# One-hots of the edge stage moved from VectorE to ScalarE, value weighing moved one step later, sums one unit further behind

## The chip, the core and the metric

One NeuronCore of a Trainium2 chip. The metric is the time of one execution on the device in microseconds; lower is better. Before the change three executions took 5720.52, 5721.61 and 5729.41 us, median 5721.61 us.

## What is computed

One graph layer over 12,500 nodes with 256 features and 212,500 edges (each edge drawn twice and one loop per node, sorted by target). `h` is the rectified layer norm of `x`. Then:

```python
xn = layernorm(h) * ln_w + ln_b
w_phys = (silu(rbf @ w1 + b1) @ w2 + b2) * cutoff[:, None]
msg_phys = xn[col] * w_phys
Q, K, V = heads(xn @ wq + bq), heads(xn @ wk + bk), heads(xn @ wv + bv)
scores = sum(Q[row] * K[col], axis=-1) / sqrt(HD) * cutoff[:, None]
attn = softmax(scores, axis=1)                 # over the 8 heads of an edge
combined = msg_phys + gate * (attn[..., None] * V[col]).reshape(-1, H)
aggr = segment_sum(combined, row, n)
out = x + h + aggr @ wo + bo
```

## The kernel before

The program has three blocks, one after the other: `prep` (the edges are sorted into 98 buckets of 128 target nodes; filters, keys, values and queries are computed), `edges` (the edge stage, from about 2588 us to the last 130 us) and `finish` (the product with `wo`). The change lies in `edges`, apart from a padding of a table of bucket numbers.

The edge stage works on 880 **units** of 256 edges, each a tile of 128 partitions by 2 halves. A unit has a slot `k`, one of `DEPTH` = 8, in every ring of buffers. Every engine runs the same loop over units, eight to a turn of the loop, and the order on each is written out by hand; engines meet at semaphores that count units.

- **SyncE** loads the edge records of a unit (`rec`, L1010): 256 filter values, the cutoff, the place of the target in its bucket and the source's number. It does so once the unit eight earlier has been multiplied, weighed and made into one-hots.
- **GpSimd** issues two indirect DMAs per unit, one per half (L1029), that gather a row of keys, values and normed features (`kvx`, 768 floats) for each edge. The gather of unit v waits for `ag_done` to reach v - 7: the unit v - 8, which had the same slot, must have been summed. It is written five units ahead (`GATHER_AHEAD`).
- **VectorE** works in pairs of units, an even step and an odd step. `select` (L1191) makes the bf16 one-hots of two units, comparing a row of numbers with the edge's place. `query_key` (L1198) multiplies the queries in PSUM with the gathered keys. `physical` (L1203) multiplies filters and features for both units of the pair at once, so it waits for the gathers of both. `score`, `weigh` and `maximum` (L1210, L1215, L1220) reduce the products per head, scale them and find the largest; `invert`, `normalise` and `attend` (L1225, L1230, L1236) finish the softmax and weigh the values.
- **ScalarE** copies the transposed one-hots out of PSUM (`evacuate`, L1046, two units ahead), copies the one-hots to f32 (`widen`, L1052), computes four exponentials in odd steps (`exponent`, L1060), and in every step copies two buckets of sums to `aggr` (`keep`, L1070).
- **TensorE** in step u sums unit u - `LAG` with two matmuls of physical messages (L1131, here each f32 matmul shows as two) and two of values (L1134), transposes the one-hots of unit u + 3 (`turn`, L1103), fetches the queries of unit u + 2 by a matmul with a one-hot (`query`, L1111), and clears a PSUM bucket (`renew`, L1115). `LAG` is 3. In even steps it also loads bucket numbers into registers from two tables (L959), one load ahead of the sums and one between `turn` and `query`.

Three waits tie ScalarE and TensorE together. These lines say them: `turn` of unit u needs `ohT_ready` at u (unit u - 1 evacuated), `query` needs its own unit evacuated, and `renew` waits for `keep`:

```python
pe.wait_ge(s["onehot_ready"], u + 1)          # turn
pe.wait_ge(s["ohT_ready"], u)                 # turn, but the first
pe.wait_ge(s["ohT_ready"], u + 1)             # query
pool.wait_ge(s["ag_done"], u - (DEPTH - 1))   # gather of unit u
```

ScalarE evacuates unit u + 2 in its step u, as the first thing, behind whatever it did in step u - 1. In TensorE's step u the sums stand ahead of `turn`.

Of the kernel before, what the change touches and what calls it, by code (L numbers as in the profile page):

```python
# [9 lines left out]
ALU = mybir.AluOpType  # L10
ACT = mybir.ActivationFunctionType
AX_X = mybir.AxisListType.X

P = 128
# [46 lines left out]
DEPTH = 8  # L61
# [10 lines left out]
MDEPTH = 4  # L72
LAG = 3
QLAG = 2
# [838 lines left out]
def edges(nc, sem, recs, table, queries, ident, iota1, half_bucket, aggr):  # L913
# [5 lines left out]
    with ExitStack() as st:  # L919
# [3 lines left out]
        def ps(name, shape, dt=F32):  # L923
# [6 lines left out]
        iota_bf = sb("uiota_bf", [P, P], BF16)  # L930
        ohb = sb("uonehot_bf", [P, DEPTH, 2, P], BF16)
        ident_bf = sb("uident_bf", [P, P], BF16)
        oh = sb("uonehot", [P, DEPTH, 2, P])
# [9 lines left out]
        s = {n: sem("u_" + n) for n in (  # L943
            "zeroed", "narrow", "blank", "rec_waited", "onehot_ready", "widened", "turned", "ohT_ready", "qe_done",
            "qk_done", "phys_done", "scored", "weighted", "max_done", "exp_ready", "recip_done", "shared",
# [5 lines left out]
        TURNS = UNITS // DEPTH  # L951
        GATHER_AHEAD, SELECT_AHEAD, TURN_AHEAD, OUT_AHEAD, ASK_AHEAD = 5, 4, 3, 2, 2
        rec_v = recs.rearrange("(u j p) f -> u p j f", p=P, j=2)
# [42 lines left out]
        def _(sp):  # L996
# [8 lines left out]
            def unit(u, k, i, first, last):  # L1005
                if not first:
                    sp.wait_ge(s["phys_done"], u - (DEPTH - 1))
                    sp.wait_ge(s["weighted"], u - (DEPTH - 1))
                    sp.wait_ge(s["onehot_ready"], u - (DEPTH - 1))
                sp.dma_start(rec[:, k], rec_v[u] if isinstance(u, int) else rec_v[bass.ds(u, 1)].rearrange("a p j f -> p (a j) f")).then_inc(rec_in[k], 16)  # L1010
                if first and k == 2:
                    ask_first(0, q_first[0])
                if first and k == DEPTH - 2:
                    ask_first(1, q_first[1])
                if first and k == DEPTH - 1:
                    ask_first(QAHEAD, q_in)
# [24 lines left out]
        def _(act):  # L1041
            def evacuate(u, k, i, first):
# [3 lines left out]
                act.activation(ohT[:, k % 4], turn_ps[:, 0:2, :], ACT.Copy).then_inc(s["ohT_ready"], 1)  # L1046

            def widen(u, k, i, first):
                act.wait_ge(s["onehot_ready"], u + 1)
                if not first:  # L1050
                    act.wait_ge(s["ag_done"], u - (DEPTH - 1))
                act.activation(oh[:, k], ohb[:, k], ACT.Copy).then_inc(s["widened"], 1)  # L1052
# [19 lines left out]
            act.activation(half_asked[:], half_bucket[:, HPAD:HPAD + HALVES], ACT.Copy).then_inc(s["named"], 1)  # L1072
            bucket_of = [None] * 4
            for k in range(OUT_AHEAD):
                evacuate(k, k, 0, True)
                widen(k, k, 0, True)

            def unit(u, k, i, first, last):
# [4 lines left out]
                if k % 2:  # L1083
                    exponent(u, k, i, first)
                if not (first and k < LAG):
                    keep(u - LAG, bucket_of[k % 2 * 2])
# [10 lines left out]
        def _(pe):  # L1097
            def turn(u, k, i, first):
                pe.wait_ge(s["onehot_ready"], u + 1)
                if not (first and k == 0):  # L1100
# [79 lines left out]
        def _(dve):  # L1180
# [3 lines left out]

            def select(u, k, i, first):
                for n in range(2):
                    dve.wait_ge(rec_in[k + n], i * 16 + 16)
                if not first:
                    dve.wait_ge(s["widened"], u - (DEPTH - 2))
                    dve.wait_ge(s["turned"], u - (DEPTH - 2))  # L1190
                dve.tensor_tensor(pair(ohb, k), iota_bf[:].unsqueeze(1).to_broadcast([P, 4, P]),  # L1191
                                  pair(rec, k)[:, :, R_LOC:R_LOC + 1].to_broadcast([P, 4, P]), ALU.is_equal).then_inc(s["onehot_ready"], 2)

            def query_key(u, k, i, first):
# [37 lines left out]
            def attend(u, k, i, first):  # L1232
# [3 lines left out]
                dve.tensor_tensor(values, values, ex[:, q].unsqueeze(3).to_broadcast([P, 4, NH, HD]), ALU.mult).then_inc(s["av_done"], 2)  # L1236

            dve.tensor_copy(ident_bf[:], ident[:]).then_inc(s["narrow"], 1)
            dve.tensor_copy(iota_bf[:], iota1[:]).then_inc(s["narrow"], 1)
            for k in range(GATHER_AHEAD):  # L1240
                dve.memset(kvx[:, k], 0.0).then_inc(s["blank"], 1)
            dve.wait_ge(s["narrow"], 2)
            for k in range(0, SELECT_AHEAD, 2):
                select(k, k, 0, True)
            dve.memset(zeros_bf[:], 0.0).then_inc(s["zeroed"], 1)
# [4 lines left out]
            def unit(u, k, i, first, last):  # L1250
                query_key(u, k, i, first)
                if k % 2 == 0:
                    physical(u, k, i, first)
                    behind(invert, 1, u, k, i, first)
                    behind(normalise, 1, u, k, i, first)
                    behind(attend, 1, u, k, i, first)
                else:
                    score(u, k, i, first)
                    weigh(u, k, i, first)
                    maximum(u, k, i, first)  # L1260
                    ahead(select, SELECT_AHEAD - 1, u, k, i, first, last)
            turns(dve, unit)
# [153 lines left out]
```

## Time and profile before

| | us |
|---|---|
| median of three executions | 5721.61 |
| the profiled execution | 5727.87 |
| its span, first to last instruction | 5726.1 |
| TensorE busy / VectorE busy | 5242.1 (92%) / 4458.7 (78%) |
| ScalarE busy / GpSimd busy | 3117.6 (54%) / 4114.1 (72%) |
| mean granted TensorE clock, share of full speed | 0.987 |

Times below are microseconds from the start of the span. "Idle before, with an arrow" names what ended the idle time of an engine. A DMA's landing is the time from its issue to its last completion signal. TensorE's ends are modelled. The edge stage covers about half of the span, and its inner part repeats itself every pair of units.

### The profile page before, as it was taken

The page shows a single profiled execution, that of the slowest core. Times are in us where ns is not written, and L with a number is a line of the kernel's source. Part 1 is how long each engine was busy: PE and PEld are TensorE (multiplying, and loading weights), DVE is VectorE, ACT ScalarE, POOL GpSimd, SP SyncE. Part 2 cuts the span into 40 slices and gives each one's busy share as a digit, 9 for nine tenths or more (in the row PEclk, how much of TensorE's full clock was granted, in tenths as well). Part 3 has the DMA queues.
Part 4 walks back from the last instruction along what each step waited for, and adds up shares of the span by engine and source line. Part 5 has one row for each costly group of instructions (what it writes and reads, how often), then busy time and mean ns, then how long its engine had stood idle before and what let it go on. Part 6 is the DMA issues. An engine that isn't in the chain of part 4 may idle for free. (4 is left out here: it accounts for less than half of the span.)

```text
span 5726.1 us, 115218 instructions
## 1 busy us (share of the span) xinstructions
PE 5242.1 (92%) x24352; PEld 3838.2 (67%) x24353; DVE 4458.7 (78%) x7861; ACT 3117.6 (54%) x9962; POOL 4114.1 (72%) x3476
## 2 busy tenths in 40 slices
PE   3889999999999999996899999999999999999999
PEld 3556666666666666664666666666666666666667
DVE  8889976666655554226899999999999999999995
ACT  4546565666666666563455555555555555555553
POOL 1567777777777777675777777777777777777770
PEclk9989999999999999997999999999999999999999
DMA  6234354444444444438999999999999999999955
GB/s 196 90 109 150 121 169 165 156 134 157 165 155 142 150 166 159 142 125 299 312 307 303 305 308 304 303 305 303 308 305 306 307 307 304 304 306 306 308 185 180
DMA packets 584396, 1306.11 MB, mean 228 GB/s; under 512 B 81246, under 2 KB 384134, under 8 KB 582961
## 3 DMA queue, kind: packets, MB, share of 16 engines
q0 software_dynamic: 221536, 881.08, 44.2%
q1 hardware_dynamic: 311796, 345.48, 20.4%
q10 hardware_dynamic: 50850, 77.03, 3.7%
q8 instruction: 95, 1.56, 0.1%
q14 instruction: 119, 0.97, 0.1%
HBM read 1024.15 MB, written 324.38 MB: 236 GB/s over the span
## 5 line engine op out<-in xcount | busy, mean ns | idle before, releaser
L1029 POOL DMA_INDIRECT ukvx<-kvx_table,urec x1760 | 2302.3, 1308 | 705.0 <-issue 640.5
L339 POOL DMA_INDIRECT records<-rows,slot_i x1660 | 1743.9, 1051 | 682.8 <-issue 468.5
L694 PE MATMUL w_ps<-w2s,hid 128*128 128x256 f32 x6656 | 1553.9, 387 | 51.3 <-DVE rows L608 51.1
L694 PEld LDWEIGHTS w_ps<-w2s,hid 128*128 128x128 f32 x6656 | 1249.9, 193 | 375.3 <-issue 156.5
L608 DVE TENSOR_TENSOR rows<-w_ps,b2b 128x512 f32<-128x512 f32 x832 | 571.3, 687 | 744.1 <-PE w_ps L694 743.9
L1131 PE MATMUL ag_ps<-ukvx,uonehot 128*128 128x256 f32 x3520 | 987.3, 403 | 153.5 <-DVE ukvx L1203 78.2
L1111 PE MATMUL uq_ps<-aggr,uonehotT 128*128 x3520 | 974.9, 400 | 0.3 <-issue 0.3
L808 ACT ACTIVATE hid<-hid_ps,b1t 128x512 f32<-128x512 f32 x832 | 525.4, 682 | 820.9 <-PE hid_ps L683 806.2
L1134 PE MATMUL ag_ps<-ukvx,uonehot 128*128 128x256 f32 x3520 | 906.5, 380 | 1.0 <-DVE ukvx L1236 1.0
L1060 ACT ACTIVATE uexp<-uscores,umax 128x8 f32<-128x8 f32 x1760 | 507.5, 289 | 649.2 <-DVE umax L1220 649.1
L1131 PEld LDWEIGHTS ag_ps<-ukvx,uonehot 128*128 128x128 f32 x3520 | 600.1, 190 | 372.2 <-issue 273.9
L1046 ACT ACTIVATE uonehotT<-turn_ps 128x256 f32<-128x256 bf16 x880 | 328.6, 373 | 831.8 <-PE turn_ps L1103 826.7
L829 ACT ACTIVATE rows<-rows 128x256 f32<-128x256 f32 x1664 | 706.9, 504 | 66.5 <-DVE rows L608 66.3
L1134 PEld LDWEIGHTS ag_ps<-ukvx,uonehot 128*128 128x128 f32 x3520 | 670.9, 191 | 93.6 <-DVE ukvx L1236 1.8
L1111 PEld LDWEIGHTS uq_ps<-aggr,uonehotT 128*128 128x128 f32 x3520 | 601.1, 190 | 90.3 <-issue 0.6
L1198 DVE TENSOR_TENSOR ukvx<-uq_ps,ukvx 128x512 f32<-128x512 f32 x880 | 601.3, 683 | 0.5 <-PE uq_ps L1111 0.5
L1210 DVE TENSOR_REDUCE uscores<-ukvx 128x32 f32<-128x1024 f32 x440 | 536.7, 1220 | 50.5 <-DVE ukvx L1198 20.6
L1236 DVE TENSOR_TENSOR ukvx<-ukvx,uexp 128x1024 f32<-128x1024 f32 x440 | 539.2, 1225 | 45.7
L1203 DVE TENSOR_TENSOR ukvx<-urec,ukvx 128x1024 f32<-128x1024 f32 x440 | 534.6, 1215 | 11.3 <-DMA ukvx<-kvx_table,urec 11.1
L1070 ACT ACTIVATE aggr<-ag_ps x880 | 510.0, 580 | 2.7 <-ACT aggr L1070 1.6
L683 PE MATMUL hid_ps<-rT,w1d 64*128 64x512 f32 x1664 | 472.8, 645 | 26.7 <-ACT hid L808 20.6
L441 DVE TENSOR_TENSOR_SCAN cs_ps<-eq,run 128x512 f32<-128x512 bf16 (+1 forms) x396 | 405.8, 1025 | 28.4 <-DVE run L449 11.1
(174 smaller groups left out, 4629.6 us busy)
## 6 DMA issues: line engine op xcount, KB each, us to landing
urec<-records SPq DMA_DIRECT2D x880, 260.0 KB, 6.3
rbf_in<-in_edge_attr SPq DMA_DIRECT2D x207, 256.0 KB, 3.0
kvx_table<-kvx ACTq DMA_DIRECT2D x10, 3456.0 KB, 14.5
ukvx<-kvx_table,urec POOLq DMA_INDIRECT x1760, 5.9
records<-rows,slot_i POOLq DMA_INDIRECT x1661, 2.1
records<-kvx SPq DMA_DIRECT2D x1, 13000.0 KB
aggr<-query_table SPq DMA_DIRECT2D x7, 1792.0 KB, 20.1
fbase<-x_plus_h SPq DMA_DIRECT2D x14, 896.0 KB, 7.2
```

What stands on the lines that cost most here:

```text
L339: pool.indirect_dma_start(recs, bass.IndirectOffsetOnAxis(ap=slot_i[:, q, t:t + 1], axis=0), rows[:, q, t, :], None).then_inc(scattered[q] ...
L608: dve.tensor_tensor(rows[:, q, 2 * j:2 * j + 2, 0:H], w_ps[j % 2][:], b2b[:].unsqueeze(1).to_broadcast([P, 2, H]), ALU.add).then_inc(s["w_ ...
L694: m = pe.matmul(w_ps[j % 2][:, h, :], hid[:, k % 2, c, h, j * P:(j + 1) * P], w2s[:, c, :], start=(h == 0 and c == 0), stop=(c == 1), skip ...
L829: m = act.activation(rows[:, q, t, 0:H], rows[:, q, t, 0:H], ACT.Copy, scale=rows[:, q, t, R_CUT:R_CUT + 1])
L1029: pool.indirect_dma_start(kvx[:, k, j, :], None, table, bass.IndirectOffsetOnAxis(ap=rec[:, k, j, R_DST:R_DST + 1].bitcast(I32), axis=0), ...
L1111: m = pe.matmul(q_ps[k % 3][:, j, :], ohT[:, k % 4, j, :], aggr[:, bass.ds(buckets[j] + QLAG, 1), :].rearrange("p a f -> p (a f)"), start= ...
L1131: pe.matmul(to[j], oh[:, k, j, :], kvx[:, k, j, 2 * H:3 * H], start=False, stop=False, skip_group_check=True)
L1134: m = pe.matmul(to[j], oh[:, k, j, :], kvx[:, k, j, H:2 * H], start=False, stop=(j == 1), skip_group_check=True)
L1198: dve.tensor_tensor(kvx[:, k, :, 0:H], q_ps[k % 3][:], kvx[:, k, :, 0:H], ALU.mult).then_inc(s["qk_done"], 1)
L1203: dve.tensor_tensor(both, pair(rec, k)[:, :, 0:H], both, ALU.mult).then_inc(s["phys_done"], 2)
L1210: dve.tensor_reduce(sc[:, q], pair(kvx, k - 1)[:, :, 0:H].rearrange("p r (h d) -> p r h d", h=NH), AX_X, ALU.add).then_inc(s["scored"], 2)
L1236: dve.tensor_tensor(values, values, ex[:, q].unsqueeze(3).to_broadcast([P, 4, NH, HD]), ALU.mult).then_inc(s["av_done"], 2)
```

## The change

ScalarE makes the one-hots in two steps: `spread` writes |number - place| for each half with the per-partition place as bias (two instructions of 128x128, unit u + 5), and `pick` turns that into max(0, 1 - that) for the whole unit (one instruction of 128x256, in place, unit u + 4). VectorE's `select` is gone. `invert`, `normalise` and `attend` move from VectorE's even step (one unit behind) to its odd step, ahead of `score`, where they treat the pair before. `LAG` grows from 3 to 4, so TensorE sums one unit later. Everything that waited for `onehot_ready` now waits for `picked`.

```diff
-LAG = 3
+LAG = 4
...
-        GATHER_AHEAD, SELECT_AHEAD, TURN_AHEAD, OUT_AHEAD, ASK_AHEAD = 5, 4, 3, 2, 2
+        GATHER_AHEAD, SPREAD_AHEAD, TURN_AHEAD, OUT_AHEAD, ASK_AHEAD = 5, 5, 3, 2, 2
...
+            def spread(u, k, i, first):
+                act.wait_ge(rec_in[k], i * 16 + 16)
+                if not first:
+                    act.wait_ge(s["widened"], u - (DEPTH - 1))
+                    act.wait_ge(s["turned"], u - (DEPTH - 1))
+                for j in range(2):
+                    m = act.activation(ohb[:, k, j, :], iota_bf[:], ACT.Abs, scale=-1.0, bias=rec[:, k, j, R_LOC:R_LOC + 1])
+                m.then_inc(s["spread"], 1)
+
+            def pick(u, k, i, first):
+                act.wait_ge(s["spread"], u + 1)
+                act.activation(ohb[:, k], ohb[:, k], ACT.Relu, scale=-1.0, bias=one[:, 0:1]).then_inc(s["picked"], 1)
...
+            for k in range(SPREAD_AHEAD):
+                spread(k, k, 0, True)
+                if k:
+                    pick(k - 1, k - 1, 0, True)
...
                 if k % 2:
                     exponent(u, k, i, first)
+                ahead(spread, SPREAD_AHEAD, u, k, i, first, last)
+                ahead(pick, SPREAD_AHEAD - 1, u, k, i, first, last)
                 if not (first and k < LAG):
                     keep(u - LAG, bucket_of[k % 2 * 2])
...
                 if k % 2 == 0:
                     physical(u, k, i, first)
-                    behind(invert, 1, u, k, i, first)
-                    behind(normalise, 1, u, k, i, first)
-                    behind(attend, 1, u, k, i, first)
                 else:
+                    behind(invert, 2, u, k, i, first)
+                    behind(normalise, 2, u, k, i, first)
+                    behind(attend, 2, u, k, i, first)
                     score(u, k, i, first)
                     weigh(u, k, i, first)
                     maximum(u, k, i, first)
-                    ahead(select, SELECT_AHEAD - 1, u, k, i, first, last)
```

VectorE, the inner loop of the edge stage, one pair of units (`ukvx` are the gathered rows, `uq_ps` the queries in PSUM, `urec` the records), before:

```order
L1198 TENSOR_TENSOR ukvx<-uq_ps,ukvx 128x2x256
L1203 TENSOR_TENSOR ukvx<-urec,ukvx 128x4x256
L1225 RECIPROCAL usum<-usum 128x4
L1230 TENSOR_TENSOR uexp<-uexp,usum 128x32
L1236 TENSOR_TENSOR ukvx<-ukvx,uexp 128x4x256
L1198 TENSOR_TENSOR ukvx<-uq_ps,ukvx 128x2x256
L1210 TENSOR_REDUCE uscores<-ukvx 128x32
L1215 SCALAR_TENSOR_TENSOR uscores<-uscores,urec 128x32
L1220 TENSOR_REDUCE umax<-uscores 128x4
L1191 TENSOR_TENSOR uonehot_bf<-uiota_bf,urec 128x512
```

and after (L1211, L1216 and so on are the same operations under new line numbers):

```order
L1211 TENSOR_TENSOR ukvx<-uq_ps,ukvx 128x2x256
L1216 TENSOR_TENSOR ukvx<-urec,ukvx 128x4x256
L1211 TENSOR_TENSOR ukvx<-uq_ps,ukvx 128x2x256
L1238 RECIPROCAL usum<-usum 128x4
L1243 TENSOR_TENSOR uexp<-uexp,usum 128x32
L1249 TENSOR_TENSOR ukvx<-ukvx,uexp 128x4x256
L1223 TENSOR_REDUCE uscores<-ukvx 128x32
L1228 SCALAR_TENSOR_TENSOR uscores<-uscores,urec 128x32
L1233 TENSOR_REDUCE umax<-uscores 128x4
```

Ten instructions became nine, and the value weighing stands between the second product with the queries and the reduction of the scores.

ScalarE, an odd step and the head of the even step behind it, before:

```order
L1046 ACTIVATE uonehotT<-turn_ps 128x256
L1052 ACTIVATE uonehot<-uonehot_bf 128x256
L1060 ACTIVATE uexp,usum<-uscores,umax 128x8 x4
L1070 REGISTER_ALU x2
L1070 ISA
L1070 REGISTER_ALU
L1070 ISA
L1070 ACTIVATE aggr<-ag_ps 128x512
L959 ISA
L959 TENSOR_LOAD half_bucket
L1043 REGISTER_ALU
L1046 ACTIVATE uonehotT<-turn_ps 128x256
```

and after:

```order
L1074 ACTIVATE uexp,usum<-uscores,umax 128x8 x4
L1055 ACTIVATE uonehot_bf<-uiota_bf,urec 128x128 x2
L1059 REGISTER_ALU
L1060 ACTIVATE uonehot_bf<-uonehot_bf,uone 128x256
L1084 REGISTER_ALU x2
L1084 ISA
L1084 REGISTER_ALU
L1084 ISA
L1084 ACTIVATE aggr<-ag_ps 128x512
L960 ISA
L960 TENSOR_LOAD half_bucket
L1047 ACTIVATE uonehotT<-turn_ps 128x256
```

Three instructions came between the exponentials and the copy of the sums, and so also ahead of the next unit's `evacuate` (now L1047).

## Rows read from the trace of the kernel before

**Rows 1.** Engines by stretch, inner edge stage (busy us and instructions, clock, DMA share, GB/s)

```profile
3200.00:3600.00 400.00, 366.27 (x1777) 278.13 (x1776) 363.16 (x594) 207.07 (x835) 311.61 (x238) 1.00 0.92 306
```

**Rows 2.** Waits, 3000 to 5000 us (engine and line, releaser: us, times, longest)

```profile
PE turn_ps L1103 <- DVE uonehot_bf L1191: 63.0, 222, 0.8
...
DVE ukvx L1203 <- DMA ukvx<-kvx_table,urec: 0.3, 1, 0.3
```

**Rows 3.** Timeline, VectorE: a pair and the starts of the next two (start, duration)

```profile
3504.63 0.68 DVE L1198 TENSOR_TENSOR ukvx<-uq_ps,ukvx 128x512 f32<-128x512 f32 x1
3505.23 1.22 DVE L1203 TENSOR_TENSOR ukvx<-urec,ukvx 128x1024 f32<-128x1024 f32 x1
3506.36 0.17 DVE L1225 RECIPROCAL usum<-usum 128x4 f32<-128x4 f32 x1
3506.93 1.23 DVE L1236 TENSOR_TENSOR ukvx<-ukvx,uexp 128x1024 f32<-128x1024 f32 x1
3508.07 0.69 DVE L1198 TENSOR_TENSOR ukvx<-uq_ps,ukvx 128x512 f32<-128x512 f32 x1
3508.85 1.22 DVE L1210 TENSOR_REDUCE uscores<-ukvx 128x32 f32<-128x1024 f32 x1
3510.17 0.19 DVE L1215 SCALAR_TENSOR_TENSOR uscores<-uscores,urec 128x32 f32<-128x32 f32 x1
3510.47 0.19 DVE L1220 TENSOR_REDUCE umax<-uscores 128x4 f32<-128x32 f32 x1
3510.70 0.69 DVE L1191 TENSOR_TENSOR uonehot_bf<-uiota_bf,urec 128x512 bf16<-128x512 bf16 x1
3511.91 1.22 DVE L1203 TENSOR_TENSOR ukvx<-urec,ukvx 128x1024 f32<-128x1024 f32 x1
3518.69 1.21 DVE L1203 TENSOR_TENSOR ukvx<-urec,ukvx 128x1024 f32<-128x1024 f32 x1
```

**Rows 4.** Timeline, ScalarE: first exponential, copy of the sums, next evacuation

```profile
3510.69 0.30 ACT L1060 ACTIVATE uexp<-uscores,umax 128x8 f32<-128x8 f32 x1 [1.52 <-DVE umax L1220]
3511.84 0.57 ACT L1070 ACTIVATE aggr<-ag_ps  x1
3512.32 0.36 ACT L1046 ACTIVATE uonehotT<-turn_ps 128x256 f32<-128x256 bf16 x1
```

**Rows 5.** The page's group of ScalarE with a per-partition scale, 256 elements

```profile
L829 ACT ACTIVATE rows<-rows 128x256 f32<-128x256 f32 x1664 | 706.9, 504 | 66.5 <-DVE rows L608 66.3
```

**Rows 6.** Timeline, TensorE: from a query to the next turn and query

```profile
3508.28 1.08 PE L1111 MATMUL uq_ps<-aggr,uonehotT 128*128 x4
3509.20 0.17 PE L1115 MATMUL ag_ps<-uzeros_bf 128*128 128x2 bf16 x1
3510.18 1.03 PE L1134 MATMUL ag_ps<-ukvx,uonehot 128*128 128x256 f32 x4
3511.45 0.28 PE L1103 MATMUL turn_ps<-uident_bf,uonehot_bf 128*128 128x128 bf16 x2 [0.24 <-DVE uonehot_bf L1191]
3511.67 1.12 PE L1111 MATMUL uq_ps<-aggr,uonehotT 128*128 x4
```

**Rows 7.** TensorE's register loads, 3000 to 5000 us (ns min/median/max, first and last start)

```profile
L959 PEldq TENSOR_LOAD <-half_asked x297: 328/332/351, 3000.4 to 4999.6; - x149
```

**Rows 8.** Timeline, GpSimd: three gathers (duration, idle before)

```profile
3509.34 1.01 POOL L1029 DMA_INDIRECT ukvx<-kvx_table,urec  x1 [0.30 <-issue]
3510.65 1.01 POOL L1029 DMA_INDIRECT ukvx<-kvx_table,urec  x1 [0.30 <-issue]
3512.18 1.83 POOL L1029 DMA_INDIRECT ukvx<-kvx_table,urec  x1 [0.52 <-issue]
```

**Rows 9.** Counts of L1029 and L1203, 2500 to 3500 us

```profile
L1029 POOL DMA_INDIRECT ukvx<-kvx_table,urec x521: 1000/1316/2065, 2592.2 to 3498.6; - x174
...
L1203 DVE TENSOR_TENSOR ukvx<-urec,ukvx x129: 1209/1215/1271, 2614.9 to 3498.4; 128x1024 f32<-128x1024 f32 x129
```

**Rows 10.** Landing of the gathers, 3000 to 5000 us

```profile
DMA to landing us min/median/max: 4.0/5.9/7.6
```

More of the change, by code:

```diff
@@ L931, in edges @@
         ohb = sb("uonehot_bf", [P, DEPTH, 2, P], BF16)
+        one = sb("uone", [P, 1])
         ident_bf = sb("uident_bf", [P, P], BF16)
@@ L943, in edges @@
         s = {n: sem("u_" + n) for n in (
-            "zeroed", "narrow", "blank", "rec_waited", "onehot_ready", "widened", "turned", "ohT_ready", "qe_done",
+            "zeroed", "narrow", "blank", "rec_waited", "one_ready", "spread", "picked", "widened", "turned", "ohT_ready", "qe_done",
             "qk_done", "phys_done", "scored", "weighted", "max_done", "exp_ready", "recip_done", "shared",
@@ L1008, in unit @@
                     sp.wait_ge(s["weighted"], u - (DEPTH - 1))
-                    sp.wait_ge(s["onehot_ready"], u - (DEPTH - 1))
+                    sp.wait_ge(s["picked"], u - (DEPTH - 1))
                 sp.dma_start(rec[:, k], rec_v[u] if isinstance(u, int) else rec_v[bass.ds(u, 1)].rearrange("a p j f -> p (a j) f")).then_inc(rec_in[k], 16)
@@ L1046, in evacuate @@
                 act.activation(ohT[:, k % 4], turn_ps[:, 0:2, :], ACT.Copy).then_inc(s["ohT_ready"], 1)
+            def spread(u, k, i, first):
[9 more added lines that the diff above has]
+                act.activation(ohb[:, k], ohb[:, k], ACT.Relu, scale=-1.0, bias=one[:, 0:1]).then_inc(s["picked"], 1)
             def widen(u, k, i, first):
-                act.wait_ge(s["onehot_ready"], u + 1)
+                act.wait_ge(s["picked"], u + 1)
                 if not first:
@@ L1073, in _ @@
             bucket_of = [None] * 4
+            act.wait_ge(s["narrow"], 2)
+            act.wait_ge(s["one_ready"], 1)
+            for k in range(SPREAD_AHEAD):
+                spread(k, k, 0, True)
+                if k:
+                    pick(k - 1, k - 1, 0, True)
             for k in range(OUT_AHEAD):
@@ L1098, in turn @@
             def turn(u, k, i, first):
-                pe.wait_ge(s["onehot_ready"], u + 1)
+                pe.wait_ge(s["picked"], u + 1)
                 if not (first and k == 0):
@@ L1183, in pair @@
                 return tile[:, k:k + 2].rearrange("p k j e -> p (k j) e")
[L1185 to L1192, printed above, removed]
             def query_key(u, k, i, first):
@@ L1236, in attend @@
                 dve.tensor_tensor(values, values, ex[:, q].unsqueeze(3).to_broadcast([P, 4, NH, HD]), ALU.mult).then_inc(s["av_done"], 2)
+            dve.memset(one[:], 1.0).then_inc(s["one_ready"], 1)
             dve.tensor_copy(ident_bf[:], ident[:]).then_inc(s["narrow"], 1)
@@ L1241, in _ @@
                 dve.memset(kvx[:, k], 0.0).then_inc(s["blank"], 1)
-            dve.wait_ge(s["narrow"], 2)
-            for k in range(0, SELECT_AHEAD, 2):
-                select(k, k, 0, True)
             dve.memset(zeros_bf[:], 0.0).then_inc(s["zeroed"], 1)
```

## The prediction

> **What bounds the kernel now.** I read the stretches first, then the waits, then the timeline of one pair of units. In the inner edge stage no engine is idle for long: of 400 us TensorE is busy 366.27 and VectorE 363.16, the DMA engines 0.92 of the time at 306 GB/s, ScalarE only 207.07 [rows 1]. VectorE runs 594 instructions there, ten to a pair, so a pair takes 400 / 59.4 = 6.73 us; the three starts of L1203 say the same, 6.68 and 6.78 us apart [rows 3]. I call that period T and use 6.74. VectorE sets it: its timeline is an unbroken row of instructions with gaps of about 0.1 us behind dependent ones, it waited for gathered rows once in 2000 us, and TensorE's `turn` waited 222 times for VectorE's one-hots [rows 2]. 440 pairs take 440 x 6.74 = 2966 us of the span of 5726.1.
>
> GpSimd's place needs counting. By 3498.6 it had issued 521 gathers, so the last was the first half of unit 260; VectorE had started L1203 129 times, the last at 3498.4 for units 256 and 257 [rows 9]. Counted on from there, the gather at 3510.65 is the second half of unit 263 [rows 8], and the L1203 that reads it is the one at 3518.69 [rows 3]: 8.04 us later. It lands 5.9 us after its start in the median, 4.0 to 7.6 at the ends [rows 10]. So the rows come in about 2.1 us early. **That slack is what the change spends.**
>
> **The change part by part**, per pair.
>
> VectorE loses `select`: 0.69 us long, and 0.61 from start to start where the next instruction overlaps it. Written out by starts from [rows 3]: L1198 to L1203 0.60, L1203 to the next 1.13, L1198 again 0.60, L1225 to L1236 0.57, L1236 to the next 1.14, L1210 to L1215 1.32, L1215 to L1220 0.30, L1220 to the next 0.23. The sum is 5.89 us: VectorE alone would save 0.85 us a pair, 374 us in all.
>
> TensorE cannot follow that far. Its busy time is 366.27 / 59.4 = 6.17 us a pair, its waits for one-hots 63.0 us over 297 pairs, 0.21 a pair [rows 1, 2]. With that wait gone it needs between 6.17 and 6.74 - 0.21 = 6.53; I take 6.35, since some of its gaps are its own register loads.
>
> ScalarE gains four `spread` and two `pick` a pair. The trace of before has no 128x128 activation with a per-partition bias. The bounds are the exponentials, 8 elements with such a bias, 0.30 us [rows 4], and 256 elements with a per-partition scale, 0.504 us [rows 5]. Consecutive ones overlap: 706.9 us over 1664 is 0.42 from start to start [rows 5], 0.08 under the duration. 128 elements lie halfway: 0.39, or 0.30 from start to start; `pick` is the 256-element case, 0.42. Per pair 4 x 0.30 + 2 x 0.42 = 2.0 us more on 207.07 / 59.4 = 3.49, so 5.5 of 6.74: ScalarE does not become the bound by its work. It becomes part of a chain.
>
> The Trainium skill speaks against this move (ScalarE: Activation LUTs, Rules for kernel authors): rectifying, adding and multiplying belong on VectorE, which is faster per element. By its figures in What ACT_TABLE_LOAD costs, an activation with a pointer bias takes 280 ns + 0.833 ns per element; an estimate from that is 0.387 us for `spread` and 0.493 for `pick`, the same sum as above. Rows agree that ScalarE spends more (2.0 us for VectorE's 0.69), but ScalarE was idle for half of the time.
>
> **The chain that closes.** I follow it around once, from L1203 of pair n. On VectorE the score chain now comes behind the moved weighing: 1.13 + 0.60 + 0.57 + 1.14 + 1.32 + 0.30, then 0.22 to 0.30 until the first exponential starts [rows 3, 4]: 5.31 us. ScalarE: exponentials 1.15 (3510.69 to 3511.84), two `spread` 0.60, `pick` 0.42, `keep` 0.48 until the next `evacuate`, which takes 0.36 [rows 4], 0.05 to TensorE: 3.06. TensorE's `turn` in the even step waits for that evacuation. Behind it: 0.22 to the query (3511.45 to 3511.67), 0.92 to `renew`, 0.98 to the value sums, 1.03 to their end [rows 6]: 3.15. In the even step a register load of 0.33 us stands between `turn` and `query` [rows 7] and can no longer run ahead, because the engine's queue is held at `turn`; with the instructions around it I add 0.5 (bounds 0 and 0.8): 3.65. That sum frees a slot: GpSimd starts the gather 0.97 after the sums' end (3511.21 to 3512.18), the second half 1.31 later (3509.34 to 3510.65) [rows 6, 8], it lands 5.9 later, and L1203 starts 0.1 after. Together 5.31 + 3.06 + 3.65 + 0.97 + 1.31 + 5.9 + 0.1 = 20.30 us.
>
> Which pair is reached? TensorE's odd step e + 3 (e even) now sums unit e - 1, since `LAG` is 4, and frees the gather of e + 7, in the pair three behind e. So 3T cannot be under 20.30: T is at least 6.77. Before, with `LAG` 3, the same step freed the gather one unit further on, and the chain lacked the weighing (2.3 us with its gaps), `spread` and `pick` (1.0): it had room. **The loop asks for as much as VectorE asks now.** VectorE would stand idle and wait for gathers.
>
> One thing comes on top. Gathers whose start falls into L1203 or L1236 take longer: the one at 3512.18, 0.27 after L1203 began, took 1.83 us and not 1.01, ending 0.88 after L1203's end (3513.13) [rows 3, 8]. In the loop above the second half starts 14.30 us after L1203 of pair n, and L1203 of pair n + 2 runs from 13.54 to 14.76. If the hold costs the remaining 0.46 us, T is 20.76 / 3 = 6.92. Between 6.77 and 6.92 I take 6.83: 440 x 0.09 = 40 us more than now.
>
> Head and end: five `spread` and four `pick` stand ahead of the first evacuation, 5 x 0.60 + 4 x 0.42 = 4.7 us, of which the records' loading hides some, and one more unit is summed behind the last, 0.98 + 1.03 = 2.0 us. I add 5 us. The other moves (SyncE's wait for `picked` in place of `onehot_ready`, `widen`'s, the padded table) cost nothing: SyncE waits for `weighted` of the same units, which comes later than `picked`. If it did not, records would come late to `spread`.
>
> The sum is made against the profiled execution: 5727.9 + 40 + 5 = 5773 us. That execution stands 6 us above the median of three, so the median to expect is a little lower; I say **5770**.
>
> **The rivals.**
>
> 1. *The chain is shorter than I count.* Gathers land in 5.3 us when records are not in flight beside them, and the register load stays hidden. Then 3T is 20.30 - 0.6 - 0.3 = 19.4, T 6.47 to 6.6, at 6.55 a saving of 0.19 x 440 - 5 = 79 us: 5650. For it: landings from 4.0 to 7.6 in one stage. Against: the traffic stays as dense. This is the case on the other side, and it decides from 3T under 20.2.
> 2. *The chain has slack throughout* (landings near the 4.0 end), and TensorE becomes the bound at 6.35: 440 x 0.39 - 5 = 167 us less, 5560. For it: TensorE is within 0.4 us of the period now.
> 3. *GpSimd is held in every round.* If the held second half then lands 6.1 us or more after L1203 ends, the loop settles where it slips in just ahead of L1203, 2T = 14.4, T = 7.2: 440 x 0.46 + 5 = 207 us more, 5935. For it: the durations of 1.0 and 1.8 in [rows 8]. Against: a longer period eases the DMA load. The Trainium skill names this contention (GPSIMD Engine Reference, its table of specifications: the SBUF interfaces are shared with VectorE, with contention under two SBUF inputs); L1203 has two SBUF inputs, and the trace agrees.
> 4. *Nothing measurable*, T within 0.025 of 6.74 less the ends.
> 5. The change might not do what it says if Abs and Relu needed another table of functions than the exponential, with a load in each step. The program order has one load ahead of the loop, as before; I give it nothing.
>
> **How the numbers follow.** Chances: forecast 0.42 (5745 to 5840), rival 1 0.22, rival 2 0.14, rival 3 0.12, no change 0.10. About 0.2%, 11 us, is what a measurement of this kernel can tell from nothing. Faster: 0.22 + 0.14 = 0.36. Slower: 0.42 + 0.12 = 0.54. Same: 0.10. The range leaves out most of rival 2 and the far half of rival 3: 5625 to 5900. The forecast's own range is 5745 to 5840.
>
> **What would show it.** VectorE's busy time a pair falls by 0.6 us and its idle time rises by more; the waits list L1203 (now L1216) behind the gather's DMA, hundreds of times instead of once. ScalarE is busy some 5.5 us a pair. TensorE's `turn` waits for ScalarE in even steps. The gathers' starts follow TensorE's sums by 0.9 to 1.0 us, with an odd unit's second half 20 us behind the L1203 three pairs earlier. I am wrong if VectorE shows no wait for DMA, or if the pair takes under 6.6 us.

## The result and the profile after

| | us |
|---|---|
| the changed kernel, median of 4 runs | 5774.61 (5771.86 to 5778.52) |
| the kernel before, same chip, median of 4 runs | 5725.51 (5720.52 to 5731.91) |
| ratio, 95% interval | 1.0086 (1.0068 to 1.0103) |
| the profiled execution after: time, span | 5778.52, 5776.4 |

Slower by 49 us. The stretch of [rows 1], in the changed kernel:

```profile
3200.00:3600.00 400.00, 357.41 (x1764) 280.68 (x1764) 322.74 (x528) 311.44 (x1173) 307.69 (x235) 0.99 0.91 303
```

VectorE now runs nine instructions a pair of units: a pair takes 400 / (528 / 9) = 6.82 us, where the kernel before took 6.73. Its busy time per pair fell from 6.11 to 5.50 us, and it idles for 1.3. The waits from 3000 to 5000 us (total, times, longest) say on what:

```profile
POOL ukvx L1030 <- issue: 369.6, 1064, 1.3
ACT uexp L1074 <- DVE umax L1233: 341.2, 232, 2.8
DVE ukvx L1216 <- DMA ukvx<-kvx_table,urec: 237.3, 243, 2.2
...
PE turn_ps L1125 <- ACT uonehotT L1047: 100.9, 159, 1.7
...
POOL ukvx L1030 <- PE ag_ps L1156: 77.2, 109, 2.7
```

L1216 is L1203 of [rows 2]: 243 waits for gathered rows instead of one. TensorE's `turn` no longer waits for VectorE but for ScalarE's evacuation, and GpSimd waits 109 times for TensorE's sums. In the timeline of all engines the parts of the chain follow each other (start, duration, what was waited for):

```profile
3496.92 1.23 DVE L1216 TENSOR_TENSOR ukvx<-urec,ukvx 128x1024 f32<-128x1024 f32 x1 [0.89 <-DMA ukvx<-kvx_table,urec]
...
3502.21 0.30 ACT L1074 ACTIVATE uexp<-uscores,umax 128x8 f32<-128x8 f32 x1 [1.83 <-issue]
...
3505.33 0.27 PE L1125 MATMUL turn_ps<-uident_bf,uonehot_bf 128*128 128x128 bf16 x2 [0.72 <-ACT uonehotT L1047]
...
3505.48 1.23 DVE L1249 TENSOR_TENSOR ukvx<-ukvx,uexp 128x1024 f32<-128x1024 f32 x1
3505.57 2.01 POOL L1030 DMA_INDIRECT ukvx<-kvx_table,urec  x1 [0.30 <-issue]
...
3508.00 1.03 PE L1156 MATMUL ag_ps<-ukvx,uonehot 128*128 128x256 f32 x4
...
3509.93 1.00 POOL L1030 DMA_INDIRECT ukvx<-kvx_table,urec  x1 [1.04 <-PE ag_ps L1156]
...
3511.24 1.37 POOL L1030 DMA_INDIRECT ukvx<-kvx_table,urec  x1 [0.30 <-issue]
...
3512.82 1.22 DVE L1249 TENSOR_TENSOR ukvx<-ukvx,uexp 128x1024 f32<-128x1024 f32 x1
3512.91 2.01 POOL L1030 DMA_INDIRECT ukvx<-kvx_table,urec  x1 [0.30 <-issue]
...
3516.36 1.21 DVE L1216 TENSOR_TENSOR ukvx<-urec,ukvx 128x1024 f32<-128x1024 f32 x1
```

From the first L1216 to the exponential 5.29 us, to `turn` 3.12, to the end of the sums (3509.03) 3.70, to the gather 0.90, to its second half 1.31, and 5.12 to the L1216 that reads it, three pairs later. This round took 19.44 us and its last L1216 did not wait; the next two, from 3503.17 to 3524.41 and from 3510.51 to 3530.97, took 21.24 and 20.46 and ended in waits. Three periods are 3 x 6.82 = 20.46. Counted in the trace over all 294 rounds between 3000 and 5000 us, the six parts take 5.30, 3.17, 3.66, 1.11, 1.38 and 5.85 us in the mean, 20.47 together.

Another thing is to be seen there, at 3505.48 and 3512.82: a gather whose issue starts 0.09 us after the moved weighing, L1249, takes 2.01 us and ends 0.87 us after it (0.88 at 3512.82). Undisturbed a gather takes 1.00. One that takes longer because of such an instruction beside it is called held below.

### The profile page after: what moved, and what is told of

Read it like the earlier page. It is cut to its first block and busy times, and to the rows that moved or that the text cites. A ratio compares the mean times of both kernels' runs of the same rounds, so it can differ in the third digit from the quotient of the medians.

```text
span 5776.4 us, 117845 instructions
## 1 busy us (share of the span) xinstructions
PE 5201.4 (90%) x24352; PEld 3863.4 (67%) x24353; DVE 4183.7 (72%) x7422; ACT 3926.6 (68%) x12602; POOL 4128.9 (71%) x3476
## 5 line engine op out<-in xcount | busy, mean ns | idle before, releaser
L1216 DVE TENSOR_TENSOR ukvx<-urec,ukvx 128x1024 f32<-128x1024 f32 x440 | 539.0, 1225 | 357.7 <-DMA ukvx<-kvx_table,urec 355.8
L1211 DVE TENSOR_TENSOR ukvx<-uq_ps,ukvx 128x512 f32<-128x512 f32 x880 | 604.6, 687 | 82.9 <-PE uq_ps L1133 52.7
L1055 ACT ACTIVATE uonehot_bf<-uiota_bf,urec 128x128 bf16<-128x128 bf16 x1760 | 599.7, 389 | 41.8 <-DMA urec<-records 41.8
L1249 DVE TENSOR_TENSOR ukvx<-ukvx,uexp 128x1024 f32<-128x1024 f32 x440 | 539.1, 1225 | 45.7
L1125 PE MATMUL turn_ps<-uident_bf,uonehot_bf 128*128 128x128 bf16 x1760 | 243.1, 220 | 230.3 <-ACT uonehotT L1047 202.5
```

The lines of the kernel that those rows point to most:

```text
L1055: m = act.activation(ohb[:, k, j, :], iota_bf[:], ACT.Abs, scale=-1.0, bias=rec[:, k, j, R_LOC:R_LOC + 1])
L1211: dve.tensor_tensor(kvx[:, k, :, 0:H], q_ps[k % 3][:], kvx[:, k, :, 0:H], ALU.mult).then_inc(s["qk_done"], 1)
L1216: dve.tensor_tensor(both, pair(rec, k)[:, :, 0:H], both, ALU.mult).then_inc(s["phys_done"], 2)
```

## The experiments

**The three parts, taken apart.** The change moves the one-hots to ScalarE, moves the weighing into VectorE's odd step, and sets `LAG` to 4. Four kernels undo or make single parts, and later a fifth. In the first `LAG` alone goes back.

```
-LAG = 4
+LAG = 3
```

> The changed kernel with LAG back at 3. Theory G (the loop from L1216 through ScalarE, TensorE's sums and the gather back to L1216, which LAG 4 closes one unit too late): the gather of a unit is freed one unit, some 3.4 us, sooner, VectorE's wait for gathered rows disappears (from 237 us in 2000 to under 30), and the pair falls from 6.82 us to what TensorE or GpSimd need, 6.35 to 6.5: 5570 to 5640 us. Rival V (one-hots on ScalarE cost TensorE waits whatever the lag): the pair stays at 6.8, 5760 to 5790 us. Rival W (with LAG 3 the sums now wait for the value weighing, which moved one step later): TensorE idles before L1156, 5700 us or more.

Measured: 5701.15 us, ratio 0.9951 (0.9934 to 0.9967). The sums' lag does cost time, 73 us here, but the first expectation fell: it asked for 5570 to 5640 us and for VectorE's wait to go, and L1216 still waited for gathered rows 244 times, 195.5 us of 2000. Something else holds this version up; a test for it comes below.

In the second and third the weighing goes back into the even step, with `LAG` 3 and with 4:

```
                 if k % 2 == 0:
                     physical(u, k, i, first)
+                    behind(invert, 1, u, k, i, first)
+                    behind(normalise, 1, u, k, i, first)
+                    behind(attend, 1, u, k, i, first)
                 else:
-                    behind(invert, 2, u, k, i, first)
-                    behind(normalise, 2, u, k, i, first)
-                    behind(attend, 2, u, k, i, first)
```

> Only the one-hots moved: LAG 3 and the weighing back in the even step. Theory G: no wait for gathers either; VectorE has 6.13 us of work in a row, so TensorE or GpSimd set the pair at 6.35 to 6.5: 5570 to 5640 us, within 10 us of the run with the weighing moved. Rival V: 5760 or more. Rival W: this one is faster than the run with the weighing moved by over 30 us.

> The changed kernel with the weighing back in the even step, LAG 4. Theory G: from L1203 to the exponentials the weighing stands in the way in both orders (5.46 us before, 5.31 after by the rows), so nothing changes: 5760 to 5795 us. Rival M (the moved weighing is what lengthened the chain by 2.3 us, as the prediction put it): 3T falls by 2.3, the pair to 6.5 or less, 5640 us or less.

Measured: 5511.36 us with `LAG` 3, ratio 0.9618 (0.9602 to 0.9634), below all that I had expected, and 5761.09 with `LAG` 4, ratio 1.0061 (1.0044 to 1.0078), where the loop had put it. The one-hots on ScalarE alone are worth 217 us. With `LAG` 3 the stretch reads as follows, 64.7 pairs of 6.19 us:

```profile
3200.00:3600.00 400.00, 386.37 (x1937) 307.67 (x1938) 357.13 (x582) 343.00 (x1293) 297.36 (x258) 1.00 0.96 333
```

TensorE is busy 0.97 of it, and L1216 waited for gathered rows 40 times in 2000 us, 19.7 us in all. That is rival 2 of the prediction, reached with one of the three parts.

The fourth is the kernel before with `LAG` 4 and nothing else:

```
-LAG = 3
+LAG = 4
```

> The kernel before with LAG 4 and nothing else. Theory G: the chain without spread and pick and without the held register load is 19.3 us or less, 3T at least 6.4 and so under VectorE's 6.74: no change, 5715 to 5735 us, with VectorE's wait for gathers still under 30 us in 2000. Rival L (the lag alone costs the time): 5760 us or more and the wait for gathers appears here too.

Measured: 5895.04 us, ratio 1.0284 (1.0265 to 1.0303). I had expected no change: this expectation fell. The waits from 3000 to 5000 us of this kernel:

```profile
POOL ukvx L1029 <- PE ag_ps L1134: 347.3, 190, 6.7
PEld turn_ps L1103 <- DVE uonehot_bf L1191: 256.0, 261, 3.8
PE turn_ps L1103 <- DVE uonehot_bf L1191: 151.7, 204, 3.4
DVE ukvx L1203 <- DMA ukvx<-kvx_table,urec: 85.7, 131, 3.1
```

GpSimd waits for the sums 190 times (the kernel before: 11 times, 11.9 us), `turn` waits for the one-hots 151.7 us instead of 63.0, and L1203 waits for gathered rows 131 times instead of once [rows 2]. A chain closes here too, through `select` at the end of VectorE's odd step. One round of it:

```profile
3500.25 1.23 DVE L1203 TENSOR_TENSOR ukvx<-urec,ukvx 128x1024 f32<-128x1024 f32 x1 [0.88 <-DMA ukvx<-kvx_table,urec]
...
3505.83 0.69 DVE L1191 TENSOR_TENSOR uonehot_bf<-uiota_bf,urec 128x512 bf16<-128x512 bf16 x1
...
3506.58 0.28 PE L1103 MATMUL turn_ps<-uident_bf,uonehot_bf 128*128 128x128 bf16 x2 [1.31 <-DVE uonehot_bf L1191]
...
3509.98 0.28 PE L1103 MATMUL turn_ps<-uident_bf,uonehot_bf 128*128 128x128 bf16 x2
...
3511.99 1.03 PE L1134 MATMUL ag_ps<-ukvx,uonehot 128*128 128x256 f32 x4
...
3513.92 1.91 POOL L1029 DMA_INDIRECT ukvx<-kvx_table,urec  x1 [0.56 <-issue]
...
3516.14 1.41 POOL L1029 DMA_INDIRECT ukvx<-kvx_table,urec  x1 [0.30 <-issue]
...
3520.76 1.23 DVE L1203 TENSOR_TENSOR ukvx<-urec,ukvx 128x1024 f32<-128x1024 f32 x1
```

Counted over 280 rounds, the parts are 5.55 us from L1203 to `select`, 0.82 to the odd step's `turn`, 3.57 to the `turn` of the next step, 3.04 to the end of the sums, 1.05 to the gather, 1.53 to its second half and 5.86 to the L1203 that reads it: 21.42, three periods of 7.14. In the kernel before, with `LAG` 3, the sums that free the slot stand one step earlier, ahead of that `turn`: they end 0.16 us after its start. The last part is 7.96 us there, of which some 2.1 are room.

The fifth moves the weighing in the kernel before and nothing else, the second diff read backwards.

> The kernel before with the weighing moved into VectorE's odd step and nothing else (one-hots stay on VectorE, LAG 3). Theory P: GpSimd is held for the same 2.01 us twice a pair and needs up to 4 x (1.36 + 0.305) = 6.66 us, but VectorE needs 6.74 here anyway, so nothing changes by more than 30 us: 5715 to 5760. Theory W (the moved weighing costs 190 us by its place): 5880 to 5940.

Measured: 5650.49 us, ratio 0.9868 (0.9851 to 0.9884). A gain, outside both expectations. VectorE's rows suggest where it comes from:

```profile
3500.53 1.23 DVE L1236 TENSOR_TENSOR ukvx<-ukvx,uexp 128x1024 f32<-128x1024 f32 x1
3501.68 1.21 DVE L1210 TENSOR_REDUCE uscores<-ukvx 128x32 f32<-128x1024 f32 x1
```

Before, the scores' L1210 stood right behind L1198, whose result it reads, and started 0.78 us after it [rows 3]; independent instructions follow L1198 after 0.60. The weighing now stands between the two, and this 0.18 us, 79 us over 440 pairs, is covered. That accounts for the gain of 76; no run tests it apart.

All the combinations that were run, in us (the kernel before took 5726 to 5730 beside these runs):

| weighing, `LAG` | one-hots on VectorE | one-hots on ScalarE |
|---|---|---|
| even step, 3 | 5726 (before) | 5511 |
| odd step, 3 | 5650 | 5701 |
| even step, 4 | 5895 | 5761 |
| odd step, 4 | not run | 5775 (after) |

`LAG` 4 costs 73 to 250 us. The moved weighing gains 76 us while VectorE is the bound and costs 190 once the one-hots are gone, with `LAG` 3; with `LAG` 4 it costs 14. I did not expect that reversal, and the next runs go after it.

**Does GpSimd, held, cost the 190 us?** In the version with both moves and `LAG` 3, GpSimd's group from 3000 to 5000 us is

```profile
L1030 POOL DMA_INDIRECT ukvx<-kvx_table,urec x1202 | 1633.2, 1359 | 368.0 <-issue 332.7 <-PE ag_ps L1156 34.4 <-DMA urec<-records 0.9
```

Busy and idle time fill the window in any kernel. That GpSimd is never free is to be read from the idle time before a gather: 368.0 / 1202 = 0.306 us in the mean, where 0.30 lies between gathers that follow each other at once [rows 8]. Nor is it TensorE that it waits for: counted in the trace, the first gather of an odd unit starts 4.3 us after the end of the sums that free its slot (median), against 0.97 in the changed kernel. So GpSimd is the bound here.

With the weighing in the even step the mean duration is 1164 ns and not 1359. The rows of that version, 5511 us, say why:

```profile
3507.30 1.22 DVE L1216 TENSOR_TENSOR ukvx<-urec,ukvx 128x1024 f32<-128x1024 f32 x1
...
3507.97 1.42 POOL L1030 DMA_INDIRECT ukvx<-kvx_table,urec  x1 [0.37 <-issue]
...
3509.00 1.23 DVE L1249 TENSOR_TENSOR ukvx<-ukvx,uexp 128x1024 f32<-128x1024 f32 x1
...
3509.70 1.41 POOL L1030 DMA_INDIRECT ukvx<-kvx_table,urec  x1 [0.30 <-issue]
```

A held gather ends 0.88 us after the VectorE instruction, whenever it began: here 0.87 after L1216 and 0.88 after L1249. So the gather behind one that L1216 held starts 1.22 + 0.88 + 0.30 = 2.40 us after L1216's start. In the even step the weighing starts 1.70 after L1216, so this gather comes 0.70 into it and takes 1.41 us. In the odd step one more L1211 stands between the two, the weighing starts 2.31 after L1216, and the gather comes 0.09 into it and takes 2.01. The move makes the same hold 0.60 us longer in each pair; over 440 pairs that is an estimate of 264 us of GpSimd's time.

The test replaces the weighing's multiplication, which has two operands in SBUF, by a reduction of the same values with one. It leaves the weighing of the values out:

```
-                dve.tensor_tensor(values, values, ex[:, q].unsqueeze(3).to_broadcast([P, 4, NH, HD]), ALU.mult).then_inc(s["av_done"], 2)
+                dve.tensor_reduce(spare[:, q], values, AX_X, ALU.add).then_inc(s["av_done"], 2)
```

`spare` is a new small tile.

> The version with one-hots on ScalarE, the weighing in VectorE's odd step and LAG 3 took 5701 us, 190 more than the one with the weighing left in the even step (5511). Here attend's multiplication, which reads two SBUF operands for 1.23 us (L1249), is replaced by a reduction over the same 128x1024 values into a spare tile: one operand, about 1.21 us like L1223, same place, same waits and signals. It leaves the weighing of the values out. Theory P (GpSimd is held by L1249 and is the bound: 1202 gathers in 2000 us at a mean of 1.359 us plus 0.305 between them fill it entirely, 6.66 us a pair): the gathers' 2.01 us durations go, the mean falls to 1.08 to 1.18 us, GpSimd alone would need 5.5 to 5.9 us a pair, TensorE binds as in the 5511 version, and the time is 5490 to 5540 us. Theory W (the place of the weighing in the order of VectorE, or its length, costs the 190 us): the time stays at 5690 to 5710 whatever the durations on GpSimd do.

> The changed kernel (5775 us) with the same replacement: attend's two-operand multiplication becomes a one-operand reduction of the same length, leaving the weighing of the values out. Theory loop (LAG 4 closes a chain through VectorE, ScalarE, TensorE, GpSimd and the gather's DMA that takes three pairs, and the held second half adds at most 0.46 us to it): a pair gets at most 0.15 us shorter, 66 us in all, so 5705 to 5765, with waits of L1216 for the gather's DMA still above 150 us in 2000. Theory P alone (holding of GpSimd is the whole loss, at LAG 4 as at LAG 3): 5490 to 5560 us. A theory in which neither matters: 5770 to 5780.

> Control for the two others: the 5511 us version (one-hots on ScalarE, weighing in the even step, LAG 3) with the same replacement, leaving the weighing of the values out. There the gathers that run long do so behind L1211 and L1243, and only few behind L1249, and TensorE is busy 0.97 of the time. If TensorE binds, the time stays within 15 us of 5511 (5496 to 5526). If what the reduction gives is a faster or less demanding VectorE in general and not the gathers' freedom, this one gains as many of the 190 us as the LAG 3 version with the moved weighing does, that is, it falls clearly under 5480.

Measured: 5447.43 us with both moves and `LAG` 3 (ratio 0.9507, 0.9491 to 0.9523), 5702.43 in the changed kernel with `LAG` 4 (0.9950, 0.9933 to 0.9966), 5492.11 in the control (0.9591, 0.9575 to 0.9607). The first one's group, for the same stretch:

```profile
L1031 POOL DMA_INDIRECT ukvx<-kvx_table,urec x1319 | 1375.4, 1043 | 625.2 <-issue 454.0 <-PE ag_ps L1157 162.6 <-DMA urec<-records 8.5
```

The mean duration falls by 316 ns, and the time by 254 us, to below the 5490 to 5540 expected. The control, which has the reduction in the even step, gains 19, 4 more than expected. Where the weighing holds nothing, its moved place gains 45 us (5447 against 5492); where it does, the same place costs 190. So it is not the place or the length alone that costs the 190 us, but the hold that the place makes longer.

The reduction differs from the multiplication in one more thing: it writes 32 elements a partition and not 1024. The rows speak against that as the cause. L1211 writes to SBUF too, but one of its two operands lies in PSUM, and it holds no gather. In the changed kernel:

```profile
3515.75 0.69 DVE L1211 TENSOR_TENSOR ukvx<-uq_ps,ukvx 128x512 f32<-128x512 f32 x1
...
3515.86 1.00 POOL L1030 DMA_INDIRECT ukvx<-kvx_table,urec  x1 [0.93 <-PE ag_ps L1156]
```

Counted in the version with both moves and `LAG` 3, from 3000 to 5000 us: 124 gathers started beside L1211 and none took over 1.02 us; 299 started beside L1249, with a mean of 1.98. L1211 is shorter, 0.69 us, but that does not explain it, as multiplications of 0.69 us with both operands in SBUF hold gathers too (in the next version below). By these rows it is the second operand in SBUF that holds them.

With `LAG` 4 only 72 us come back, a little more than the 66 that the loop theory allowed: there the chain binds as well, and L1216 still waits for rows 216 times.

**How long does a hold last?** In the version with both moves and `LAG` 3 the multiplication is cut into two of half the size, which compute the same:

```
-                dve.tensor_tensor(values, values, ex[:, q].unsqueeze(3).to_broadcast([P, 4, NH, HD]), ALU.mult).then_inc(s["av_done"], 2)
+                weights = ex[:, q].unsqueeze(3).to_broadcast([P, 4, NH, HD])
+                dve.tensor_tensor(values[:, 0:2], values[:, 0:2], weights[:, 0:2], ALU.mult)
+                dve.tensor_tensor(values[:, 2:4], values[:, 2:4], weights[:, 2:4], ALU.mult).then_inc(s["av_done"], 2)
```

> The version with one-hots on ScalarE, the moved weighing and LAG 3 (5701 us), with attend's multiplication cut into two instructions of 128x512 each, the same work. It asks whether GpSimd gets in between two short two-operand instructions. If the hold lasts for one instruction and a waiting gather gets in at its end: the 2.01 us gathers become about 1.4 us, GpSimd needs 4 x (1.2 + 0.305) = 6.0 us, VectorE 0.06 more, and the time is 5520 to 5620. If a gather stays held as long as two-operand instructions follow each other without a gap: the durations stay at 2.0, and the time at 5690 to 5730.

Measured: 5481.90 us, ratio 0.9566 (0.9550 to 0.9582): 219 us under the same kernel uncut and 248 under the kernel before, more than the 5520 to 5620 expected. With the next one it is the fastest version that computes the reference. From its timeline:

```profile
3502.05 0.69 DVE L1250 TENSOR_TENSOR ukvx<-ukvx,uexp 128x512 f32<-128x512 f32 x1
3502.22 1.40 POOL L1030 DMA_INDIRECT ukvx<-kvx_table,urec  x1 [0.30 <-issue]
...
3502.66 0.69 DVE L1251 TENSOR_TENSOR ukvx<-ukvx,uexp 128x512 f32<-128x512 f32 x1
```

The gather took 1.40 us. It ended at 3503.62, 0.88 us after the first half and 0.27 after the second: the half that it started beside held it, and the next one did not. The next kernel cuts L1216 in the same way as well:

```
-                dve.tensor_tensor(both, pair(rec, k)[:, :, 0:H], both, ALU.mult).then_inc(s["phys_done"], 2)
+                rows = pair(rec, k)[:, :, 0:H]
+                dve.tensor_tensor(both[:, 0:2], rows[:, 0:2], both[:, 0:2], ALU.mult)
+                dve.tensor_tensor(both[:, 2:4], rows[:, 2:4], both[:, 2:4], ALU.mult).then_inc(s["phys_done"], 2)
```

> The version with attend's multiplication cut in two took 5482 us; here L1216, the other two-operand instruction of 1.22 us, is cut in two as well, the same work. The first gather of a pair still takes 1.27 us in the mean, ending 0.19 us behind L1238, which follows L1216 closely. If cutting shortens holds there too, that mean falls to 1.0 to 1.15 us, and the time goes to between the version with one-operand reductions (5447) and 5482, since TensorE, busy 0.97 of the stretch, allows no more. If TensorE's own work is the bound already, 5475 to 5490; if the extra instruction, 0.06 us a pair on VectorE, lies on a chain, up to 5510.

Measured: 5481.82 us, ratio 0.9572 (0.9559 to 0.9585), the same. GpSimd's mean fell from 1170 to 1141 ns, and VectorE's waits for gathered rows from 111 (48.5 us in 2000) to 65 (24.2 us), but that bought nothing: TensorE was busy for 387.37 of 400 us, and for 386.51 before the second cut.

**Is the chain what it was said to be?** Two kernels change its length with `LAG` at 4 or more. The first goes one further in the changed kernel:

```
-LAG = 4
+LAG = 5
```

> The changed kernel with LAG 5 in place of 4. Theory loop (a slot is freed by TensorE's sums, and the chain from L1216 through ScalarE, turn, sums, gather and its DMA back to L1216 spans three pairs, 3 x 6.82 = 20.5 us): one more unit of lag puts one more step of TensorE, about 3.1 us (half a pair of its busy time), between the same points, and the chain still spans three pairs, so a pair takes 23.6 / 3 = 7.85 us, 1.03 more, and the time is about 5775 + 440 x 1.03 = 6230 us (6150 to 6300), with waits of L1216 for the gather's DMA well above 237 us in 2000. Rival (the lag itself costs only at the head and end, and what holds GpSimd is all of the loss): 5770 to 5790. What the same step from LAG 3 to 4 cost in three pairs of runs was 73 to 250 us.

Measured: 6491.77 us, ratio 1.1330 (1.1309 to 1.1351). The direction is that of the loop and the size beyond it: 717 us where I had 455. The stretch has 427 / 9 = 47.4 pairs of 8.43 us:

```profile
3200.00:3600.00 400.00, 316.25 (x1427) 247.01 (x1425) 261.46 (x427) 254.19 (x945) 230.54 (x192) 0.90 0.77 244
```

and two groups of matmuls on physical messages, 4.2 us apart, read as follows, with TensorE's `turn` ahead of them:

```profile
3497.44 0.37 PE L1125 MATMUL turn_ps<-uident_bf,uonehot_bf 128*128 128x128 bf16 x2 [5.60 <-ACT uonehotT L1047]
...
3500.09 2.06 PE L1153 MATMUL ag_ps<-ukvx,uonehot 128*128 128x256 f32 x4
...
3504.32 1.11 PE L1153 MATMUL ag_ps<-ukvx,uonehot 128*128 128x256 f32 x4
```

The stretch of 1 us that begins at 3500 (the granted clock is the third number from the end):

```profile
3500.00:3501.00 1.00, 1.00 (x4) 0.89 (x3) 0.69 (x2) 0.84 (x6) 0.00 (x0) 0.50 0.15 59
```

TensorE had been idle for 5.60 us before that `turn`. At 3500 the granted clock was 0.50, the lower of its two levels, 1.2 GHz instead of 2.4, and a group of matmuls took 2.06 us; at 3504.32, at the full level, it took 1.11. The mean of the stretch, with TensorE idle for a fifth of it, was 0.90. That can lengthen the loop further. By the trace the lower level lasted for 454 us between 3000 and 5000, 1.9 us a pair; as work at half the clock loses at most half of that time, an estimate of what it can cost is up to 0.97 us a pair, where the missing 262 us are 0.60. So it is large enough, but how much of it lies in the loop was not separated.

The second puts `spread` and `pick` ahead of the exponentials:

```
-                if k % 2:
-                    exponent(u, k, i, first)
                 ahead(spread, SPREAD_AHEAD, u, k, i, first, last)
                 ahead(pick, SPREAD_AHEAD - 1, u, k, i, first, last)
+                if k % 2:
+                    exponent(u, k, i, first)
```

> The changed kernel with ScalarE's spread and pick placed ahead of the exponentials in the odd step and not behind them; every instruction stays. Theory loop: the two spread and the pick behind the exponentials, 1.0 us from start to start, leave the chain of three pairs, since they then run while ScalarE would wait for the maximum; a pair gets up to 0.33 us shorter, down to 6.49, where GpSimd, held, needs 4 x (1.325 + 0.305) = 6.52 itself: 5775 - 440 x 0.30 = 5640 us, 5620 to 5700. If the chain does not pass through ScalarE's odd step, or the held gathers alone set the period: 5765 to 5785.

Measured: 5754.42 us, ratio 1.0046 (1.0029 to 1.0062). 20 us came back, not 135. Its waits, 3000 to 5000 us, name what took the place:

```profile
ACT uonehot_bf L1055 <- DMA urec<-records: 255.3, 249, 2.9
DVE ukvx L1216 <- DMA ukvx<-kvx_table,urec: 213.7, 237, 2.1
```

`spread` now meets its records before they have landed and holds the exponentials queued behind it. The expectation of 5620 to 5700 us fell. The run exchanges one leg of the chain for another and doesn't measure the first; it doesn't refute the chain either.

## Why the prediction held, and where its reasons did not

- **VectorE's work.** Right: busy 5.50 us a pair against 6.11, and the time not saved. `spread` and `pick` took 389 and 496 ns (predicted 0.39 and 0.504). The rule that ScalarE should not do such work (the Trainium skill, ScalarE: Activation LUTs, Rules for kernel authors) would have kept the one-hots on VectorE; by the measurement the move alone gained 217 us, since ScalarE had the time and VectorE not.
- **The chain.** Right, leg by leg: 5.30, 3.17, 3.66, 1.11, 1.38 and 5.85 us in the mean of 294 rounds against 5.31, 3.06, 3.65, 0.97, 1.31 and 6.0, and 3T = 20.46 against 20.30. The register load behind the waiting `turn` put the query 0.74 us behind it, against the 0.22 + 0.5 counted. The rounds vary, from 19.44 to 21.24 in the three looked at, by the landing and by gathers that queue behind a held one. As the signs asked, L1216 waited for DMA 243 times, and the gather followed the sums by 0.90.
- **The hold.** The most it could add was put at 0.15 us a pair, 66 us. Freeing the weighing in the changed kernel gave 72. The time chosen inside the bounds, 6.83, was met by 6.82; 440 x (6.82 - 6.74) = 35 us leave 14 of the 49 for head, end and rounding, where I had 40 and 5. That the sum came within 5 us of the measurement is partly luck: the two errors cancel in part, and nothing had fixed 6.83 between 6.77 and 6.92. But the text looked for the hold on the second half, behind L1203. The longest gathers stand beside L1249, the weighing that the change moves, which the text didn't place against them: 290 gathers in 2000 us with a mean of 1.95 us, where the 283 beside the weighing of the kernel before took 1.41.
- **The step that failed** is the one on the state before: "the chain lacked the weighing (2.3 us with its gaps), `spread` and `pick` (1.0): it had room". The weighing stood between L1203 and L1220 before as well, 5.24 us apart in [rows 3] against 5.07 after. And `LAG` 4 alone, without `spread` and `pick` and with the weighing where it was, cost 166 us. The chain before ran through `select`, and not through `spread`, `pick` and the evacuation; it was no shorter. In the kernel with `LAG` 4 alone it takes 9.94 us from L1203 to the even step's `turn`, against 8.47 in the changed kernel, and 3.04 from there to the end of the sums against 3.66, where the register load runs late. The room was the 2.1 us between landing and use, and one more unit of lag takes half a pair, 3.4 us by the prediction's own numbers and 2.9 by the trace (3.04 instead of 0.16): it could not last. So `LAG` 4 is the costly part by itself. The one-hots' move makes the chain a little shorter, not longer: with `LAG` 4 it takes 5895 us down to 5761.
- **Rival 2** was given too little as a possibility of the parts. The one-hots' move with `LAG` 3 runs at 6.19 us a pair, under the 6.35 that I took as TensorE's need; its busy time there was 386.37 / 64.7 = 5.97 us a pair, below the 6.17 of [rows 1] that was taken for its least. Why it is less was not looked into.
- **Rival 3** was the right mechanism in the wrong place: held beside the weighing, gathers cost 72 us in the changed kernel, where the loop binds too, and 254 with `LAG` 3, where GpSimd itself becomes the bound.

So the sum was right mainly because the loop's length was. It was read as the result of the whole change, when one constant of the diff was enough to close it.

## What to carry to other kernels

When work leaves the engine that sets the period, recount the slots of the ring of buffers: a transfer can start once its slot is free, so a lag raised by one costs it a whole step of lead. Set that against the measured time between landing and use. Look at what an engine's long instructions do to a neighbour that issues indirect gathers: where they stand in the order decides how long each gather is held. Where the gathering engine is nearly full, cutting a two-operand instruction in two can be worth more than removing work. A change of several parts is best run part by part: here one part alone gained 217 us and a second alone 76, and together with the third they lost 49.

## What the runs showed of the hardware

- A gather whose issue starts beside a VectorE instruction with two SBUF operands ends 0.87 to 0.90 us after that instruction, wherever in it it started. It takes 2.01 us when it starts 0.1 us into an instruction of 1.23 us, 1.41 when it starts 0.7 into it, and 1.00 undisturbed. So the order of instructions on VectorE sets the price. In the kernel before, from 3000 to 5000 us, the 578 gathers that L1203 and L1236 held all ended so. The Trainium skill (GPSIMD Engine Reference, the table of specifications) names the contention under two SBUF inputs; these runs agree and give it a size, 254 us of 5701.
- An instruction that writes to SBUF but reads one operand from PSUM held none of 124 gathers, and a reduction with one operand held none either: with it in the weighing's place the mean of all gathers fell from 1.36 to 1.04 us.
- Of two such instructions of 0.69 us, 0.61 apart, only the one that the gather started beside held it: it ended 0.88 us after the first and 0.27 after the second.
- TensorE's granted clock was 0.50, its lower level, right after TensorE had been idle for 5.60 us, and a matmul group took 2.06 us instead of 1.11; the mean clock was 0.90 in a stretch in which it idled for 21% of the time.
